# Deformable convolution on Trainium2: a per-gather signal from GpSimd to VectorE, and another order of the first phase

## What was changed

GpSimd's gathers also raise `described` from the engine when a gather's descriptors are made, and VectorE waits on it ahead of each `lerp` of stage B. In the first phase the padding columns are written as 96 rows plus a small rest; `rows_free` is raised before the wait for the differences; blocks of image 0 load x ahead of the table write, but for the last two; the constants of `sum_taps` have a semaphore of their own; the last block turns all its rows ahead of its convolutions; and the setup of the batch norm stands later on ScalarE and VectorE.

```diff
@@ sync
+            def free_rows(n, i):
+                a = i + n * BPI
+                if not first_of_all(n, i):
+                    sp.wait_ge(table_written, a * 16)
+                if isinstance(i, int) and i == 1:
+                    sp.wait_ge(edge_written, 16 * (n + 1))
+                sp.sem_inc(rows_free, 1)
             def write_table(n, i, par):
                 a = i + n * BPI
                 t = table_v[n]
                 sp.wait_ge(differed, a * DIFFS + DIFFS)
                 sp.sem_inc(let_go, 1)
-                if not first_of_all(n, i):
-                    sp.wait_ge(table_written, a * 16)
-                if isinstance(i, int) and i == 1:
-                    sp.wait_ge(edge_written, 16 * (n + 1))
-                sp.sem_inc(rows_free, 1)
...
             def pass_block(n, m, i, par, load):
                 if n is not None:
+                    free_rows(n, i)
+                if m is None:
+                    at_end = isinstance(i, int) and i >= BPI - 2
+                    if at_end:
+                        write_table(n, i, par)
+                    x_free(n, i)
+                    load()
+                    if not at_end:
+                        write_table(n, i, par)
+                    return
+                if n is not None:
                     write_table(n, i, par)
...
-            sp.dma_start(sel[:, :], sel_in).then_inc(loaded_small, 16)
+            sp.dma_start(sel[:, :], sel_in).then_inc(loaded_sel, 16)
...
                 for col in (0, TW - 1):
-                    sp.dma_start(t[col, :, :, :].rearrange("y d c -> y (d c)"), zeros[0:TH, :]).then_inc(padded, 16)
+                    sp.dma_start(t[col, 0:H, :, :].rearrange("y d c -> y (d c)"), zeros[0:H, :]).then_inc(padded, 16)
+                    sp.dma_start(t[col, H, :, :].rearrange("d (a c) -> (d a) c", a=8),
+                                 zeros[0:16, 0:C // 8]).then_inc(padded, 16)
@@ gpsimd
                                     in_offset=bass.IndirectOffsetOnAxis(ap=idx_cur[par][:, col:col + 1], axis=0),
+                                    engine_sem=described,
                                 ).then_inc(gathered[slot][j], 16)
@@ scalar: early; the last block copies all its rows ahead of shift_partials
+            with act.Fori(1, BPI // 2 - 1) as pair:
+                early(pair)
             act.wait_ge(setup_step, 1)
             nc.scalar.activation(bn_t[:, 1, :], bn_t[:, 0, :], ACT.Sqrt).then_inc(bn_root, 1)
-            with act.Fori(1, BPI // 2) as pair:
-                early(pair)
+            early_one(BPI - 2, 0)
+            early_one(BPI - 1, 1, VISITS)
@@ vector
             def stage_b(b, par, with_a, left, last):
                 for s in range(TRIPLES):
                     for j in range(TRI):
+                        ahead = TRI * (s + RING - 2) + j + 1
+                        if not last or ahead <= TRIPLES * TRI:
+                            dve.wait_ge(described, b * (TRIPLES * TRI) + ahead)
                         if s + 1 < TRIPLES:
                             lerp(b, par, s + 1, j)
...
+            def early_one(a, par, first_turns=3):
+                for u in range(first_turns - 1):
+                    difference(a, par, u)
+                take_offsets(a, 0, zo_early[0])
+                for u in range(first_turns - 1, DIFFS):
+                    difference(a, par, u)
+                take_offsets(a, 1, zo_early[1])
+                for k in range(MATH):
+                    coordinate(a, k)
...
             take_block(0, 0)
-            with dve.Fori(1, BPI // 2) as pair:
-                early(pair)
+            early_one(BPI - 2, 0)
+            early_one(BPI - 1, 1, VISITS)
@@ tensor
-            pe.wait_ge(loaded_small, 16 * 8)
-
-            def early(a, par):
+            def early(a, par, first_turns=3):
                 await_rows(a, par)
-                turn_rows(a, par, range(3), xt_early, par * VISITS)
+                turn_rows(a, par, range(first_turns), xt_early, par * VISITS)
                 for part in range(2):
                     pe.wait_ge(z_free, a * 2 + (part + 1))
                     for g in range(HALVES * 3):
                         convolve(a, par, part, zo_early[part], g)
+                pe.wait_ge(loaded_sel, 16)
                 sum_taps(a, 0, zo_early[0])
-                turn_rows(a, par, range(3, VISITS), xt_early, par * VISITS)
+                if first_turns < VISITS:
+                    turn_rows(a, par, range(first_turns, VISITS), xt_early, par * VISITS)
                 sum_taps(a, 1, zo_early[1])
...
-            early(BPI - 1, 1)
+            early(BPI - 1, 1, VISITS)
```

More of the change, by code:

```diff
@@ L140, in build @@
         loaded_small = sem("loaded_small")
+        loaded_sel = sem("loaded_sel")
         loaded_w = sem("loaded_w")
@@ L171, in build @@
         mixed = sem("mixed")
+        described = sem("described")
         transposed = sem("transposed")
@@ L253, in pass_block @@
                 if n is not None:
+                    free_rows(n, i)
[9 more added lines that the diff above has]
+                if n is not None:
                     write_table(n, i, par)
-                if m is not None:
-                    store(m, i, 0)
+                store(m, i, 0)
                 if load is not None:
@@ L259, in pass_block @@
                     load()
-                if m is not None:
-                    store(m, i, 1)
+                store(m, i, 1)
             def pass_image(n, m):
@@ L311, in _ @@
             sp.wait_ge(edge_written, 16 * N)
-            sp.wait_ge(padded, 16 * 3 * N)
+            sp.wait_ge(padded, 16 * 5 * N)
         @block.gpsimd
@@ L321, in _ @@
                 nc.gpsimd.memset(v[:, :, :], 0.0).then_inc(filled, 1)
-            pool.wait_ge(padded, 16 * 3 * N)
+            pool.wait_ge(padded, 16 * 5 * N)
             pool.wait_ge(w_turned, W_BANKS)
@@ L436, in _ @@
             act.sem_inc(carried, 1)
+            def early_one(a, par, first_turns=3):
+                for v in range(first_turns):
+                    copy_rows(a, par, v, xt_early, par * VISITS)
+                for part in range(2):
+                    shift_partials(a, part, zo_early[part])
+                for v in range(first_turns, VISITS):
+                    copy_rows(a, par, v, xt_early, par * VISITS)
+                carry_rows(a, par)
+                sigmoid(a)
             def early(pair):
                 for par in range(2):
[L441 to L449, removed]
+                    early_one(pair * 2 + par, par)
             act.wait_ge(x_loaded[0], 32)
@@ L585, in _, with early_one @@
                 vt[0][:, 0, 0:HALVES * TAPS * NOFF].rearrange("p (g x n) -> p g x n", x=3, n=NOFF)).then_inc(woff_copied, 1)
-            dve.wait_ge(loaded_small, 16 * 8)
+            dve.wait_ge(loaded_small, 16 * 7)
+            def early_one(a, par, first_turns=3):
+                for u in range(first_turns - 1):
[6 more added lines that the diff above has]
+                    coordinate(a, k)
             def early(pair):
                 for par in range(2):
[L591 to L599, removed]
+                    early_one(pair * 2 + par, par)
             nc.vector.tensor_tensor(grid[:, :, :], grid[:, :, :],
@@ L604, in _ @@
             early(0)
+            with dve.Fori(1, BPI // 2 - 1) as pair:
+                early(pair)
             steps = [0]
```

## The program it belongs to

```python
om = _conv3x3(x, w_off) + b_off[None, :, None, None]
off_x = om[:, 0:K]
off_y = om[:, K:2 * K]
mask = jax.nn.sigmoid(om[:, 2 * K:3 * K])
...
sy = off_y + ky[None, :, None, None] + gy[None]
sx = off_x + kx[None, :, None, None] + gx[None]
val = jax.vmap(_bilinear_sample)(x, sy, sx)
val = val * mask[:, None]
out = jnp.einsum('nckhw,ock->nohw', val, w.reshape(COUT, CIN, K))
inv = gamma * jax.lax.rsqrt(var + EPS)
out = out * inv[None, :, None, None] + (beta - mean * inv)[None, :, None, None]
return jax.nn.relu(out)
```

## The kernel as it stood

| | before |
|---|---|
| median of 3 runs | 4156.93 us |
| profiled execution | 4136.43 us, span 4134.6 us |
| TensorE busy | 3604.7 us (87%) |
| VectorE busy | 3146.5 us (76%) |
| ScalarE busy | 2246.6 us (54%) |
| GpSimd busy | 2808.5 us (68%) |
| DMA moved | 1518.53 MB, mean 367 GB/s |
| packets under 512 B | 49057 of 456923 |
| first gather | 257.94 us |

### One profiled run, no edit

The page is one execution under the profiler, slowest core; times in us unless marked ns, Lnnn a source line. Parts: engine busy times, 40 slices in busy tenths (PEclk is TensorE's granted clock), DMA queues, the critical chain, the costliest instruction groups (busy, mean ns, idle before and its releaser), DMA issues.

```text
span 4134.6 us, 61192 instructions
## 1 busy us (share of the span) xinstructions
PE 3604.7 (87%) x14742; PEld 2254.1 (55%) x14742; DVE 3146.5 (76%) x6059; ACT 2246.6 (54%) x4295; POOL 2808.5 (68%) x2600
## 2 busy tenths in 40 slices
PE   4868989899889888999888989988989888888888
PEld 2545555555555555555555555555556555555555
DVE  1357778778777777888777877877778888888787
ACT  2445555555555555555555555555555555555555
POOL 0037767777777677777777777777767777777775
PEclk7889999999999999999999999999999999999999
DMA  3479999999999999999999999999999999999998
GB/s 110 146 268 388 388 357 386 381 386 393 368 381 386 390 358 370 396 390 377 398 370 388 371 375 382 393 348 390 381 385 387 403 407 410 373 375 410 376 409 340
DMA packets 456923, 1518.53 MB, mean 367 GB/s; under 512 B 49057, under 2 KB 74657, under 8 KB 456361
## 3 DMA queue, kind: packets, MB, share of 16 engines
q0 software_dynamic: 373248, 1359.12, 84.3%
q1 hardware_dynamic: 83396, 156.98, 11.1%
HBM read 1399.51 MB, written 115.62 MB: 366 GB/s over the span
## 4 chain that ended last, share of the span: by engine, by line
issue 32%; DMA 31%; POOL 14%; DVE 11%; PE 7%; ACT 2%; SPq 2%; POOLq 1%; DVEq 0%; ACTq 0%
DMA corners<-corner_table,idx_cur 31%; POOL corners L338 14%; DVE corners L546 5%; DVE val L555 5%; PE acc L698 3%; PE zo L654 1%; PE acc L654 1%; POOLq L336 1%; PE vt L687 1%; SPq L303 1%; SPq L301 1%; DVE trow L494 1%; PE xt L654 1%; ACT val L385 0%; ACT val_c L392 0%
## 5 line engine op out<-in xcount | busy, mean ns | idle before, releaser
L338 POOL DMA_INDIRECT corners<-corner_table,idx_cur x2592 | 2806.6, 1083 | 1303.6 <-issue 1006.2
L546 DVE SCALAR_TENSOR_TENSOR corners<-corners,wts_cur 128x512 f32<-128x512 f32 x2592 | 1942.4, 749 | 756.7 <-DMA corners<-corner_table,idx_cur 510.8
L698 PE MATMUL acc<-val_c,w_cko 128*128 128x384 f32 x6912 | 2472.2, 503 | 3.8 <-ACT val_c L392 3.8
L385 ACT ACTIVATE val<-corners,wts_cur 128x256 f32<-128x256 f32 x2592 | 1246.0, 507 | 921.9 <-DVE corners L546 864.1
L698 PEld LDWEIGHTS acc<-val_c,w_cko 128*128 128x128 f32 x6912 | 1301.2, 198 | 757.0 <-issue 94.2
L555 DVE SCALAR_TENSOR_TENSOR val<-corners,wts_cur,val 128x256 f32<-128x256 f32 x2592 | 1238.9, 478 | 34.4 <-ACT val L385 34.1
L687 PE MATMUL vt<-ident,val 128*128 128x128 f32 x5184 | 840.9, 284 | 440.8 <-DVE val L555 438.2
L687 PEld LDWEIGHTS vt<-ident,val 128*128 128x128 f32 x5184 | 608.9, 143 | 798.5 <-DVE val L555 575.7
L392 ACT COPY val_c<-vt 128x768 f32<-128x768 f32 x864 | 689.9, 799 | 644.5 <-PE vt L687 643.0
L654 PE MATMUL zo<-xbuf,woff_c 128*96 128x384 f32 x576 | 227.5, 518 | 0.0
L654 PE MATMUL xt<-xbuf,woff_c 128*96 128x384 f32 x432 | 174.9, 487 | 0.0
(11 more groups left out here) (66 smaller groups left out, 712.0 us busy)
## 6 DMA issues: line engine op xcount, KB each, us to landing
corner_table<-trow SPq DMA_DIRECT2D x48, 1536.0 KB, 11.1
corners<-corner_table,idx_cur POOLq DMA_INDIRECT x2592, 9.4
out<-out_sb SPq DMA_DIRECT2D x96, 384.0 KB, 8.0
xbuf<-in_x SPq DMA_DIRECT2D x80, 384.0 KB, 7.8
xbuf<-in_x SPq DMA_DIRECT2D x4, 864.0 KB
xbuf<-in_x SPq DMA_DIRECT2D x4, 672.0 KB, 8.8
corners<-in_L_conv_w SPq DMA_DIRECT2D x2, 1152.0 KB, 8.8
corner_table<-zeros SPq DMA_DIRECT2D x8, 194.0 KB
```

Source lines behind the costliest of these rows:

```text
L338: nc.gpsimd.indirect_dma_start(out=corners[:, slot, j, :], out_offset=None, in_=tables[m], in_offset=bass.IndirectOffsetOnAxis(ap=idx_cur[ ...
L385: nc.scalar.activation(val[s % 2][:, j, :], corners[:, slot, j, 0:C], ACT.Copy, scale=wts_cur[par][:, col:col + 1]).then_inc(product, 1)
L546: nc.vector.scalar_tensor_tensor(rows[:, :, 0, :], rows[:, :, 1, :], wts_cur[par][:, col:col + 1], rows[:, :, 0, :], ALU.mult, ALU.add).th ...
L698: mm = nc.tensor.matmul(acc[oh][:, 0:GPIX], w_cko[:, half * TAPS + tap, oh * P:(oh + 1) * P], val_c[s % 2][:, half, :], start=(tap == 0 an ...
```

## Timing with the edit

Run time went down by 1.6%.

| | before | after |
|---|---|---|
| median | 4154.83 us (4 runs, 4147.91 to 4163.57) | 4092.15 us (4 runs, 4078.58 to 4092.79) |
| ratio to before | 1 | 0.984, 95% interval 0.9812 to 0.9868 |
| span of the profiled execution | 4134.6 us | 4091.0 us |
| first gather | 257.94 us | 182.28 us |
| from the first gather to the end, profiled execution | 3876.7 us | 3908.7 us |

The kernel became faster by 1.6%. It was timed a second time beside another 9 runs of the kernel before: 4083.55 us, ratio 0.9852 (0.9825 to 0.9879). The first gather comes 75.7 us sooner, more than the 62.7 us between the medians.

What follows compares the result with a forecast made beforehand. It took GpSimd's 255.4 us idle before the gathers, then a nearly saturated GpSimd at 1.50 us a tile, as bounds; 4157 us less 49 before the first gather plus 2 in the steady phase gave 4110 us, range 4072 to 4138 us.

Steps and rivals of the forecast that it cites:

- The sync queue's zero writes hold up ScalarE for 37 us: First phase: twelve zero writes, many small packets, hold the sync queue to 64.44 us; ending near 22 us saves about 37 us.
- 3 to 5 us for constants and loads: First phase: TensorE's wait for small constants it doesn't need goes and loads come earlier, saving 3 to 5 us.
- The last block's table write leaves about 8 us sooner: End of first phase: row differences move ahead of twelve convolutions, so the write at 248.20 us leaves about 8 us sooner.
- The gather that VectorE waits for was nearly always described before: Steady phase: the wait asks three tiles ahead, a gather lands six tiles after issue, so the wait falls in VectorE's slack.
- The signal costs little, 0 to 5 us: Steady phase: the signal on GpSimd costs little; 0 to 5 us expected for this phase.
- a pacing that would shorten GpSimd's descriptions: Steady phase: pacing shortens stretched descriptions (0.93 us unhindered against 1.083 mean), the reason for the range's low end, 4072 us.

## Afterwards

### Why the prediction was right, and where its sum was off

**The outcome and its main cause.** The kernel got faster by 1.6% (4092 against 4155 us) because the first phase, which runs alone ahead of the gathers, got 75.7 us shorter: the first gather came at 182.3 instead of 257.9 us. The largest part is the padding, zeros written to the first and last columns of the four tables. Written as 96 rows and a rest instead of 97 rows, and nothing else changed, it brought the first gather 48.0 us forward and took 47 us off the time (ratio 0.9887, 0.9867 to 0.9907). The second is the square root of the batch norm behind the loop instead of ahead of it: alone 16.8 us earlier, 19 us less time (0.9954, 0.9936 to 0.9972). The remaining 10.9 us (75.7 - 48.0 - 16.8) are 3.5 to 6.1 us by the last block's order, and about 5.4 us until the first table write, of which a wait of TensorE for the batch norm's data seems to be most or all (6.9 us with the padding alone changed, none in the changed kernel; no run has this alone). The signal and the wait between GpSimd and VectorE gave no gain: with all else changed but without them the kernel took 4067.7 us, 0.9828 of the kernel before (0.9803 to 0.9852), against 0.984 and 0.9852 with them.

**"The sync queue's zero writes hold up ScalarE for 37 us": right, its reason wrong, and the size too small.** The forecast said that writes of 97 rows are cut into many small packets. They weren't: packets under 512 B rose from 49057 to 49433. A column of 97 rows moved at 25 to 27 GB/s with the 16 DMA engines busy to a share of 0.07, which is one engine's work; with 96 rows all were busy and 405 GB/s moved. So two columns and a row held the queue 15.35 us. The sum took the one wait of 36.9 us and 3 to 5 us for constants and loads. But block 0's own table write, its edge and the next x load stood in the same jammed queue, 7.39, 5.13 and 2.21 us long. With the padding alone changed, block 0's write left 35.3 us sooner, the time from there to block 1's write fell from 21.4 to 13.2 us, and another 4.6 us came up by block 9's. Hence 48.0 us for the padding and about 5 us for the constants, where 40 to 42 us had been put down for both.

**"The last block's table write leaves about 8 us sooner": right in kind, 4 to 6 us in size.** With the old order put back for the last block, and without signal and wait, the first gather came at 189.87 instead of 183.82 us, and 2.6 of these 6.1 us had come up ahead of the last blocks. In the changed kernel the differences were ready 3.0 us before the write could go, as it waited for the landing of the write before.

**The step that failed: the move of the batch norm's setup had no term in the sum.** It was worth 16.8 us. The square root ahead of the loop over pairs of blocks, with a sigmoid in the loop, brought two of ScalarE's function table loads into each turn: 13 loads of 1.283 us in the kernel before, 4 with the square root behind the loop. One load in each turn held up a copy that TensorE waited for (2.68 us instead of 1.24 us), and TensorE ran at a mean granted clock of 0.89 instead of 0.94 to 1.00; a pair of blocks took 31.0 instead of 25.9 to 27.5 us. The loads stood in the trace of the kernel before, and the forecast made nothing of them. The Trainium skill's page ScalarE activation tables: per-element evaluation and per-set limits, section "Table sets in the compiler and the runtime", says that the compiler places table loads per block; the loads inside the loop's body agree with it. The page's 1283 ns for one, in the section "What a function is on this engine", are the trace's too.

**"The gather that VectorE waits for was nearly always described before": borne out, for 94%.** In the kernel before 156 of 2586 blends began before that gather was described (GpSimd's instruction for it had ended), in the changed kernel none, so the wait would bind in about 6% of them. VectorE's idle time before its blends is 762 and 763 us in three profiles with the wait and 737 to 771 us in five without. On the kernel before, signal and wait together gave 0.9996 (0.9981 to 1.001).

**"The signal costs little, 0 to 5 us": open.** The mean description is 1094 to 1098 ns in three profiles with the signal and 1083 to 1090 ns in five without, 9 ns by the means, or 24 us of GpSimd's busy time over 2592 gathers. How much of that reaches the end isn't settled: -4 us on the kernel before, and in the changed kernel +16 us by the medians and 5 to 10 us by the ratios, each uncertain by 6 to 15 us. The 32 us by which the gather phase was longer in the first pair of profiles is not this cost alone; from the timed median less the first gather, the phase takes 3884 to 3891 us in four kernels without the signal (3897 us by the first four runs of the kernel before), 3885 us in the kernel before with it, and 3901 and 3910 us in two timings of the changed kernel. The signal without the wait wasn't tried.

**The number.** 4110 us was forecast and 4092 us measured, inside the range of 4072 to 4138 us. In part that is luck. The range reached that low for a pacing that would shorten GpSimd's descriptions, and they got no shorter; what filled the room was mainly the square root's move (19 us of time), which the sum didn't have. And the first phase gave 75.7 us instead of 49, of which about 13 us were not seen in the time (62.7 us between the medians), which brought the time back towards the forecast. Without signal and wait the first gather came 74.1 us sooner, and the time fell by 71 us by the ratio and 81 us by the medians. Whether signal and wait are what took the 13 us stays open.

### What to carry to other kernels

Look at the row count of a DMA before its bytes: where the GB/s of a stretch sit at a sixteenth of the usual and the queue is held, cut the odd row off (here 97 into 96 and a rest of 16 pieces) before touching any waits. Count the table loads inside a loop: a function of another table set ahead of the loop can put loads into every turn, and behind the loop it cost no more (the last pair of blocks took 30.6 us with it, 30.7 us before). When a change has many parts, give each a term, the small setup lines too; here the padding and the setup's move, two clauses of the description, brought 64.8 of the 75.7 us, and the part named first brought none.

### What the runs showed of the hardware

- A DRAM write of 97 rows of 2 KB ran at 25 to 27 GB/s, and two of them with a short row held the sync queue 15.35 us; one of 96 rows took 0.4 to 1.9 us of the queue and landed after 6.0 us (median).
- Writes behind it in the queue took 7.39 and 5.13 us to issue, against 0.36 and 0.53 us with the queue free.
- One engine of sixteen at work shows as a DMA share of 0.07 and 26 GB/s; with all at work it was 1.01 and 405 GB/s.
- Nine table loads of 1.283 us, 11.5 us together, went with 16.8 us of the first phase. TensorE waited 2.68 instead of 1.24 us for the copy behind a load, and the twelve convolutions after it took 5.73 instead of 4.03 us, part of them at the lower clock.
- Raising a semaphore from GpSimd at each gather goes with a mean description 9 ns longer (three profiles against five).
